# Latent attention: 16 chunks of maxima ahead of the items instead of 54, the rest inside and between items; the next norm's scales in two parts

## The edit

It issues 16 chunks ahead of the first item instead of 54. Before an item, TensorE issues chunks in groups of four until the chunks of the item's unit and six more are out (`plan_chunks`); inside an item four go as before. With the constants of this kernel that is 36 chunks between items (four before items 1, 6, 13, 16, 23, 26 and 33, eight before item 3) and 140 inside items 0 to 34. Seven PSUM banks serve the first 12 chunk slots instead of the first 48, three banks the later ones. The last unit's maxima are turned inside the last item of the unit before. The statistics and the scales of the next batch's norm are made in two halves, behind the maxima and behind the causal cut of units 9 and 10, instead of whole at unit 13 (VectorE) and before the cut of unit 12 (GpSimd).

```diff
--- before.py
+++ after.py
@@ -76,8 +76,9 @@
 CHUNKS, ITEMS = FIRST_CHUNK[-1], FIRST_ITEM[-1]
 MAX_SLOTS = CHUNKS + len(UNITS)
 TURN_LEAD, TAKE_LEAD = 3, 4
-ALONE = FIRST_CHUNK[4]
-ISSUED = ALONE + 6
+WIDE = 12
+ISSUED = 16
+LEAD = 6
 
 
 def unit_of(firsts, n):
@@ -114,7 +115,7 @@
     taken |= {turn_count(u, TURN_LEAD): turn_count(u, TAKE_LEAD) + 1 for u in range(len(UNITS))}
     banks, needs, last = [], [], {}
     for m in range(MAX_SLOTS):
-        bank = m % 7 if m < ALONE else m % 3
+        bank = m % 7 if m < WIDE else m % 3
         banks.append(bank)
         needs.append(taken[last[bank]] if bank in last else None)
         last[bank] = m
@@ -123,12 +124,30 @@
 
 MAX_BANK, MAX_NEEDS = plan_banks()
 K_BANK = (0, 1, 6, 7)
-XP_AFTER = tuple(ALONE + 12 * t + 6 for t in range(NT))
+NEXT_STATS = (9, 10)
+XP_AFTER = tuple(60 + 12 * t for t in range(NT))
+
+
+def plan_chunks():
+
+    before, issued = [], ISSUED
+    for n in range(ITEMS):
+        ahead = n if n < FIRST_ITEM[-2] - 1 else FIRST_ITEM[-2]
+        wanted = min(FIRST_CHUNK[unit_of(FIRST_ITEM, ahead) + 1] + LEAD, CHUNKS)
+        while issued < wanted:
+            issued = min(issued + GROUP, CHUNKS)
+        before.append(issued)
+        issued = min(issued + GROUP, CHUNKS)
+    return before
+
+
+ISSUED_BEFORE = plan_chunks()
+LAST_TURN = FIRST_ITEM[-2] - 1
 
 
 def chunks_by(n, block):
 
-    return min(ISSUED + 2 * (2 * n + block + 1), CHUNKS)
+    return min(ISSUED_BEFORE[n] + 2 * (block + 1), CHUNKS)
 
 
 def item_of(n):
@@ -545,9 +564,9 @@
                 nc.gpsimd.tensor_tensor(out, x, y, op).then_inc(pool_step, 1)
                 pool.wait_ge(pool_step, step())
 
-            def self_scales(step, b, use):
-
-                for h in range(2):
+            def self_scales(step, b, use, halves=range(2)):
+
+                for h in halves:
                     var, u, v, s2 = part(mv[:, :, 1], h), part(tmp1, h), part(tmp2, h), part(scale2, h)
                     pool.wait_ge(stats_ready, norm_count(b, use, h))
                     combine(step, u, var, part(c_eps5, h), ALU.add)
@@ -610,9 +629,9 @@
                                             channel_multiplier=-1).then_inc(mdiag_done, 1)
 
                 for u in range(len(UNITS)):
-                    if u == 12:
-                        self_scales(step, b, NORM_NEXT)
                     keep_causal(u)
+                    if u in NEXT_STATS:
+                        self_scales(step, b, NORM_NEXT, [NEXT_STATS.index(u)])
 
 
                 for h in range(2):
@@ -1218,12 +1237,14 @@
                     turn_keys(use)
                 chunks(6, ISSUED)
                 pe.wait_ge(kt_taken, b * (2 * NG) + 2 * NG)
-                pe.wait_ge(ms_taken, b * MAX_SLOTS + chunk_count(ALONE - 1, TAKE_LEAD) + 1)
+                pe.wait_ge(ms_taken, b * MAX_SLOTS + WIDE)
                 issued = ISSUED
                 for n in range(ITEMS):
-                    if issued == CHUNKS and chunks_by(n - 2, 1) < CHUNKS:
-                        turn_max(len(UNITS) - 1)
+                    chunks(issued, ISSUED_BEFORE[n])
+                    issued = ISSUED_BEFORE[n]
                     for pair in range(2):
+                        if n == LAST_TURN and pair == 1:
+                            turn_max(len(UNITS) - 1)
                         item_scores(n, pair, issued, chunks_by(n, pair))
                         issued = chunks_by(n, pair)
                         if n >= 2:
@@ -1566,10 +1587,9 @@
                     for u in range(len(UNITS)):
                         if s == turn_at(u, TAKE_LEAD):
                             take_max(u)
-                            if u == 13:
+                            if u in NEXT_STATS:
                                 dve.wait_ge(x_in, b * 16 + 32)
-                                for h in range(2):
-                                    row_stats(step, xin, h)
+                                row_stats(step, xin, NEXT_STATS.index(u))
                     max_chunk(s)
                     if s in XP_AFTER:
                         t = XP_AFTER.index(s)
```

## The computation

```
q = apply_rope((x @ Wq.T) by heads)                      # 16 heads x 16
latent = layernorm(x @ Wdkv.T, ln_g, ln_b)
k = apply_rope((latent @ Wuk.T) by heads)
v = (latent @ Wuv.T) by heads
scores = einsum('bhqd,bhkd->bhqk', q, k) / sqrt(16)
attn = softmax(where(causal, scores, -inf))
out = einsum('bhqk,bhkd->bhqd', attn, v) @ Wo.T
```

## Where the time went without the edit

| what | value |
|---|---|
| median of 3 runs | 2877.09 us (2875.61 to 2881.78) |
| the profiled execution | 2874.53 us, span 2872.8 us |
| TensorE matmul busy | 2710.1 us, 94% of the span |
| VectorE busy | 1395.7 us, 49% |
| ScalarE busy | 1090.1 us, 38% |
| GpSimd busy | 298.3 us, 10% |
| mean granted TensorE clock | 0.948 |

### Its profile

The page is one execution under the profiler, slowest core; times in us unless marked ns, Lnnn a source line. Parts: engine busy times, 40 slices in busy tenths (PEclk is TensorE's granted clock), DMA queues, the critical chain, the costliest instruction groups (busy, mean ns, idle before and its releaser), DMA issues.

```text
span 2872.8 us, 43672 instructions
## 1 busy us (share of the span) xinstructions
PE 2710.1 (94%) x16662; PEld 1701.5 (59%) x16663; DVE 1395.7 (49%) x3906; ACT 1090.1 (38%) x2028; POOL 298.3 (10%) x457
## 2 busy tenths in 40 slices
PE   7999999999999999999999999989999999987998
PEld 4565665455565665455556565455556565457997
DVE  3434466644333467643343566643343566643443
ACT  3444232543444232544543422534543423531221
POOL 1000010122000010122000010122000010113111
PEclk9999996999999997999999996989999997988999
DMA  3000000001000000001000000001000000032111
GB/s 97 11 12 1 15 1 1 2 13 41 12 12 0 16 1 1 2 13 41 17 6 1 15 1 1 1 13 47 12 6 1 15 1 1 2 127 91 55 53 37
DMA packets 32426, 57.09 MB, mean 20 GB/s; under 512 B 6981, under 2 KB 23443, under 8 KB 31859
## 3 DMA queue, kind: packets, MB, share of 16 engines
q1 hardware_dynamic: 27490, 41.56, 4.6%
q0 software_dynamic: 4752, 13.02, 1.2%
HBM read 40.24 MB, written 14.32 MB: 19 GB/s over the span
## 4 chain that ended last, share of the span: by engine, by line
PE 87%; DVE 4%; ACT 3%; issue 3%; POOL 2%; DMA 0%; SPq 0%; DVEq 0%; ACTq 0%; POOLq 0%
PE ps L942 9%; PE ps L1189 8%; PE ps L1157 8%; PE ps L914 8%; PE ps L887 8%; PE ps L1207 6%; PE ps L872 5%; PE ps L932 5%; PE ps L1278 4%; PE ps L1292 4%; PE ps L897 4%; PE ps L1034 3%; PE ps L1052 2%; PE ps L843 1%; PE ps L1063 1%
## 5 line engine op out<-in xcount | busy, mean ns | idle before, releaser
L1157 PE MATMUL ps<-arena 32*128 32x512 f32 (+3 forms) x1536 | 476.9, 639 | 13.6 <-DVE arena L1552 10.2
L1380 DVE TENSOR_REDUCE neg_max<-ps 128x1 f32<-128x128 f32 (+7 forms) x256 | 194.1, 758 | 568.3 <-PE ps L917 568.0
L780 ACT ACTIVATE arena<-ps 128x1024 f32<-128x1024 f32 (+1 forms) x320 | 300.5, 939 | 447.0 <-PE ps L1189 446.4
L1189 PE MATMUL ps<-arena 32*128 32x256 f32 (+1 forms) x2560 | 395.9, 420 | 0.0
L942 PE MATMUL ps<-arena 128*128 128x512 f32 (+3 forms) x768 | 318.7, 502 | 5.3 <-ACT arena L698 1.4
L1189 PEld LDWEIGHTS ps<-arena 32*128 32x128 f32 x2560 | 237.5, 203 | 133.8 <-issue 105.6
L698 ACT ACTIVATE arena<-ps 128x512 f32<-128x512 f32 (+3 forms) x384 | 188.1, 491 | 295.4 <-PE ps L932 293.4
L914 PE MATMUL ps<-arena 128*128 128x512 f32 (+3 forms) x768 | 290.7, 489 | 4.4 <-ACT arena L707 4.4
L1157 PEld LDWEIGHTS ps<-arena 32*128 32x128 f32 x1536 | 194.7, 217 | 75.8 <-DVE arena L1562 23.7
L887 PE MATMUL ps<-turned_t,arena 128*128 128x512 f32 x512 | 229.7, 602 | 1.1 <-ACT turned_t L669 1.1
L1547 DVE TENSOR_REDUCE arena<-ps 128x1 f32<-128x512 f32 x256 | 167.1, 687 | 120.9 <-PE ps L1157 120.2
(11 more groups left out here) (215 smaller groups left out, 3823.5 us busy)
## 6 DMA issues: line engine op xcount, KB each, us to landing
arena<-in_w_qkv SPq DMA_DIRECT2D x32, 384.0 KB, 3.1
arena<-in_w SPq DMA_DIRECT2D x2, 4096.0 KB, 16.9
xin<-in_x SPq DMA_DIRECT2D x5, 1024.0 KB, 5.6
xres_ids<-sorted_res SPq DMA_DIRECT2D x35, 129.0 KB, 2.3
xin<-sorted_rows SPq DMA_DIRECT2D x35, 128.0 KB, 2.0
w_out<-in_w_out SPq DMA_DIRECT2D x1, 1024.0 KB
out<-xin,out_row POOLq DMA_INDIRECT x35, 2.9
sorted_res<-xin SPq DMA_DIRECT2D x4, 129.0 KB, 2.3
```

The costliest lines, as they stand in the source:

```text
L780: nc.scalar.activation(mprobs_t[n % BUFS][:, 2 * pair:2 * pair + 2, 0:QUARTER + more], ps[:, bank:bank + 2, 0:QUARTER + more], ACT.Exp).th ...
L1157: nc.tensor.matmul(ps[:, MAX_BANK[m], 0:n], q_heads_t[rows_j, g, t * P:(t + 1) * P], k_heads_t[rows_j, g, c * BANK:c * BANK + n], start=Tr ...
L1189: last = nc.tensor.matmul(ps[:, 3 + j, kb * QUARTER:kb * QUARTER + n_q], k_heads_t[rows_j, g, keys_at:keys_at + P], q_heads_t[rows_j, g, ( ...
L1380: nc.vector.tensor_reduce(neg_max[:, par, t:t + 1], ps[:, buf:buf + 2, :].rearrange("p a n -> p (a n)")[:, 0:n], AX.X, ALU.max, negate=Tru ...
```

## Expected

It took VectorE to pace the stretch ahead and called the items PE-bound. Per batch 22.9 - 12 + 4 + 5 = 20 us, 80 us for four; with a little lost at unit starts, 2800 us, range 2762 to 2838.

## On the chip

The edit hardly moved the run time (+0.32%).

The kernel after takes 2885.70 us (median of 10, 2884.03 to 2890.68) against 2876.94 us before (median of 10): ratio 1.0032, 95% interval 1.0023 to 1.0042. It is 0.3% slower; the forecast was 2800 us. The profiled execution took 2890.69 us, its span is 2888.9 us.

The account below looks back on a forecast made before the run.

Parts of the forecast that it names:

- shorter stretch ahead of the items: Latent attention, before the first item: 38 chunks leave the stretch, 22.9 us a batch, so exp on ScalarE starts earlier.
- 36 groups between items: Between items: 36 chunks return as nine groups of four, partly in VectorE's idle time; 1.3 us a group, 12 a batch.
- time at 1.2 GHz: Start of the items: low clock loses 12 us in one batch, 4 in another; a shorter slack stretch returns 4 us.
- norm in halves: Next norm's scales, now behind the causal cut: the 3.4 us without issue and the dip behind mostly go, 5 us a batch.
- The rival that was named: Items: groups stall TensorE 2.5 us each, clock at 0.50 some 50 us more a batch; about 2900 us; slower had 0.04.

## Afterwards

### Why the prediction was wrong

**Main cause.** The new order of the chunks costs 30 us: the kernel takes 2885.7 us, and 2855.7 us with the old order and only the norm in halves ("the halves alone" below). Against that kernel, in the profiled executions, whose spans differ by 38 us, the new order takes 98 us out of the stretch ahead of the items (131.7 to 33.8 us in four batches) and puts 130 us into the items (620.3 to 750.5 us); 6 us more lie outside. Of the 130 us the clock accounts for an estimated 37: the items spend 191.2 instead of 105.6 us at 1.2 GHz, and with the halves alone a batch with 30.8 us of it takes 157.0 us where one with 14.2 takes 149.9, or 0.43 us for each. (In the kernel after the same working gives 0.32, from 190.9 us with 58.0 low and 186.6 with 44.4, and so 27 us.) The other 93 us fall on the 36 groups of four chunks between items, 2.6 us each; ten items at the full clock, with the groups in one kernel and without in the other, gave 2.6 us by themselves (43.4 against 38.3 us with two groups).

**The account in the forecast's terms.** In four batches, in us; the last row's measured value is the difference of the spans, and the split between groups and clock is an estimate:

| term | forecast | measured |
|---|---|---|
| shorter stretch ahead of the items | +92 | +98 |
| 36 groups between items | -48 | -93 |
| time at 1.2 GHz | +16 | -37 |
| norm in halves | +20 | +22 |
| outside both stretches | 0 | -6 |
| sum | +80 | -16 |

So two steps failed: the price of a group, by 45 us, and the clock, by 53.

**The stretch ahead of the items: right.** The forecast took 22.9 us a batch out; 24.5 went.

**The price of a group: the first step that failed.** The forecast put 1.3 us on a group, because VectorE is idle for a third of the items and should absorb half of its 2.5 us; it put nothing on TensorE's own time, in items that TensorE bounds. A group measures 2.6 us. Cutting VectorE's part of the groups' chunks to 64 columns gave 22.6 us, TensorE's part 20.9 us, both 43.6 us: the work of both engines is paid, as in one chain, so VectorE's idle third absorbed little of it. The likely reason, argued and not shown, is that this idle time is spread between chunks: with three PSUM banks TensorE can be only three slots ahead, and each engine then waits for the other. That bank depth can do this is shown ahead of the items: with the groups gone and 52 chunks ahead, 36 chunks take 24.3 us with seven banks and 35.8 us with three, 47 us in the kernel's time. That the three banks set the price of the groups between items too is argued from the waits in the timeline (0.53 and 0.60 us in one group until VectorE freed a bank); it wasn't tried, since items and products hold the other five. What remains of a group when both cuts are made is an estimated 1.6 us (ten items with two groups: 43.0 us with 3.4 us at 1.2 GHz, against 38.3 us without groups or low clock). It was not taken apart, but the waits remain with it: in the first batch's items the weight load of chunks idles 16.6 us until VectorE has ended a step, 13.5 us with both cuts and 6.4 us without groups. It isn't just the turning of the maxima beside it: with the groups' chunks four further down the row, so that the turn was over, a group still cost 2.6 us, and the kernel took 2916.2 us, with a tenth group before item 0 and more time at 1.2 GHz.

**The clock: the second step that failed, wrong in sign.** The forecast expected a shorter slack stretch to give 4 us a batch back. Time at 1.2 GHz in the whole stage hardly changed against the halves alone (187.8 to 191.2 us); it moved. With 54 chunks ahead, 82 us of it fall into the stretch ahead of the items, where VectorE is busy for 19.45 of the last 22.7 us and TensorE has time to spare. With 16 ahead the clock falls at 445.4 us, about 1 us behind the first item's start, stays low for 34 us in the first batch, and falls again about where items 13, 23 and 33 begin, each beside a group, for 6.8 us (once 10.2). The Trainium skill, "TensorE: Matmul & The Clock Gate", section "A second HAM failure mode: psum-queue depth-cycling", tells of a clock that goes up and down when matmul groups cycle through PSUM banks with short idle times between them; the trace fits, with such a dip after item 12 in every batch, behind waits of 0.53 and 0.60 us for a bank, and none there in the kernel before. It doesn't show more: the matmuls themselves count as busy throughout there, and with the groups' chunks four further down the row that dip was gone, on the same three banks. Why the clock fell just there stays open.

**The halves of the norm: right in size, and half of the cause.** Forecast 5 us a batch; alone they give 21 us in four. The forecast saw the stall at the causal cut: exp is through at 596.87 us, but GpSimd's 9.7 us of scales hold the cut back until 604.60 us, and TensorE idles 3.59 us. It did not name the other: VectorE makes the statistics in one piece of 3.4 us, and TensorE idles 1.99 us for a bank in item 28. With the halves item 28 falls by 3.5 us and item 32 by 5.0 us, the clock dips behind the stalls (3.4 and 6.8 us) included.

**The rival that was named** (full stalls of 2.5 us a group, and a clock kept down, about 2900 us) was the nearer one: its price of a group was right (2.6 us measured), and its clock loss too large (some 50 us more at 1.2 GHz in each batch's items; 59 us more in all four, against the kernel before).

### What to carry to other kernels

Don't book an engine's idle share as room for moved work: here a burst of 2.5 us of VectorE's work cost 2.6 us, though VectorE was idle for a third of the stretch. Ask how many buffers stand between it and its feeder, and count the feeder's own time too where the feeder is the bound. Before moving filler work from a stretch where the other engine sets the pace into one that TensorE bounds, ask where the low clock will then fall. And a helper's long piece of work, a chain of scales on GpSimd or statistics on VectorE, belongs behind the instruction that others wait for, or in parts, not in front of it.

### What the runs showed of the hardware

- The same 36 chunks of up to 512 columns took 0.68 us each on seven PSUM banks and 1.00 us on three, at 1.2 GHz for 18.9 of 24.3 us with seven and throughout with three.
- TensorE's clock fell to 1.2 GHz right behind a stretch in which the profile has TensorE busy for 6.89 of 6.89 us (item 12 and its group), and came back 6.8 us later. In the kernel before it fell right behind TensorE's idle 1.99 us (586.6 us, for 3.4 us) and within its idle 3.59 us (603.7 us, for 6.8 us).
- Once low at the start of the items, the clock stayed so for 34 us in one batch of the kernel after and for 14 and then 10 us in the others, at nearly the same instructions; with the halves alone three batches had 51 us and one 34. With it single batches of one execution differ by 7 us (157.0 and 149.9 us of items).
